# A graph attention layer on one core: 500 units of 100 nodes become 32 chains of 448 units of up to 128 nodes

**Trace summary.** The page is one execution under the profiler, slowest core; times in us unless marked ns, Lnnn a source line. Parts: engine busy times, 40 slices in busy tenths (PEclk is TensorE's granted clock), DMA queues, the critical chain, the costliest instruction groups (busy, mean ns, idle before and its releaser), DMA issues.

```text
span 742.5 us, 22145 instructions
## 1 busy us (share of the span) xinstructions
PE 659.2 (89%) x5575; PEld 584.2 (79%) x5575; DVE 598.1 (81%) x2578; ACT 580.8 (78%) x1676; POOL 493.4 (66%) x521
## 2 busy tenths in 40 slices
PE   1026988999999989999989999989999999999986
PEld 1015977988987878888978898877988988888854
DVE  3134667989988978999988989778999999989793
ACT  0015987998888978999969999877999999889632
POOL 3577777777777777777777777765777777772000
PEclk9999997999998998999999999989999999999998
DMA  1445777587776877777767778757777887786233
GB/s 32 67 115 136 175 166 170 121 187 184 179 184 159 186 181 163 177 177 180 177 160 181 179 184 188 183 134 163 190 184 181 185 192 183 175 187 163 71 89 77
DMA packets 211713, 118.14 MB, mean 159 GB/s; under 512 B 86619, under 2 KB 203388, under 8 KB 211568
## 3 DMA queue, kind: packets, MB, share of 16 engines
q1 hardware_dynamic: 194672, 82.96, 45.7%
q0 software_dynamic: 16896, 33.58, 21.4%
HBM read 89.68 MB, written 26.76 MB: 157 GB/s over the span
## 4 chain that ended last, share of the span: by engine, by line
PE 48%; SPq 19%; DMA 11%; issue 8%; DVE 8%; ACT 3%; POOL 2%; ACTq 0%; DVEq 0%; POOLq 0%
PE p_out L1214 10%; PE p_out L1217 9%; PE p_h L1234 9%; SPq L649 7%; PE p_att L1257 6%; PE p_src L1265 4%; DMA xs<-in_x_dram,idx 4%; PE p_att L1252 3%; SPq L646 3%; PE p_node L1270 3%; DMA xn<-in_x_dram 2%; SPq L636 2%; PE p_h L1240 2%; SPq L708 2%; SPq L655 2%
## 5 line engine op out<-in xcount | busy, mean ns | idle before, releaser
L748 POOL DMA_INDIRECT xs<-in_x_dram,idx x500 | 477.7, 955 | 163.8 <-issue 144.7
L1126 ACT ACTIVATE rs<-xs,negmean 128x128 f32<-128x128 f32 x500 | 160.7, 401 | 109.2 <-DVE negmean L879 104.0
L1217 PEld LDWEIGHTS p_out<-v,mask 128*100 128x100 f32 x944 | 121.5, 172 | 65.0 <-issue 64.4
L865 DVE BATCH_NORM_STATS2 moments<-xs 128x6 f32<-128x128 f32 x500 | 133.6, 282 | 43.6 <-DMA xs<-in_x_dram,idx 32.5
L1130 ACT ACTIVATE rn<-xn,negmean 100x128 f32<-100x128 f32 x500 | 158.9, 396 | 0.0
L1234 PE MATMUL p_h<-w_h,rsT 128*128 128x132 f32 x1000 | 143.6, 290 | 9.6 <-ACT efT L1163 9.6
L869 DVE BATCH_NORM_STATS2 moments<-xn 100x6 f32<-100x128 f32 x500 | 121.5, 277 | 35.0 <-DMA xn<-in_x_dram 34.5
L1234 PEld LDWEIGHTS p_h<-w_h,rsT 128*128 128x128 f32 x1000 | 130.9, 202 | 10.2 <-issue 10.2
L1214 PE MATMUL p_out<-xn,ident 100*100 100x512 f32 x236 | 132.0, 642 | 4.7 <-ACT o L1149 4.6
L1217 PE MATMUL p_out<-v,mask 128*100 128x128 f32 x944 | 127.3, 279 | 0.0
L1257 PE MATMUL p_att<-w_tgt,rnT 128*100 128x4 f32 x1000 | 108.3, 231 | 0.0
(11 more groups left out here) (122 smaller groups left out, 756.7 us busy)
## 6 DMA issues: line engine op xcount, KB each, us to landing
xn<-in_x_dram SPq DMA_DIRECT2D x125, 200.0 KB
out_dram<-o SPq DMA_DIRECT2D x125, 200.0 KB
ef<-in_edge_attr_dram SPq DMA_DIRECT2D x500, 32.0 KB
rel_row<-relative_node_scratch SPq DMA_DIRECT2D x125, 100.0 KB
xs<-in_x_dram,idx POOLq DMA_INDIRECT x500
same_as_before_scratch<-hs SPq DMA_DIRECT2D x4, 252.0 KB
flags<-same_as_before_scratch SPq DMA_DIRECT2D x25, 40.3 KB
hs<-in_dst_dram SPq DMA_DIRECT2D x1, 195.3 KB
```

What stands on the lines that cost most here:

```text
L748: gp.indirect_dma_start(out=xs[:, s.at % GB, i, :], out_offset=None, in_=x, in_offset=bass.IndirectOffsetOnAxis(ap=idx[:, b, u:u + 1], axis=0)
L865: nc.vector.bn_stats(flat[:, u, 0, :], xs[:, s.at % GB, i, :]).then_inc(stats_raw, 1)
L1126: last = nc.scalar.activation(rs[:, s.at % SHORT, i, :], xs[:, s.at % GB, i, :], ACT.Relu, scale=2.0, bias=negmean2[:, s.at % SHORT, i, 0:1])
L1217: last = nc.tensor.matmul(sums_bank[0:NT, i, :], mask[:, s.at % SHORT, i, :], v[:, s.at % SHORT, i, :], start=False, stop=i == GU - 1)
```

**Timings so far.**

| what | value |
|---|---|
| median of 3 runs | 740.16 us (739.91 to 742.71) |
| the profiled execution's own time | 744.2 us |
| its span | 742.5 us |
| mean granted TensorE clock | 0.964 |
| PE, matmul | 659.2 us busy, 89% of the span |
| DVE | 598.1 us, 81% |
| ACT | 580.8 us, 78% |
| POOL | 493.4 us, 66% |
| DMA moved | 118.14 MB, mean 159 GB/s |

**Computes.**

```python
h = jnp.maximum(_layernorm(x, axis=-1), 0.0)             # x: (50000, 128)
h = (h @ W_node.T).reshape(num_nodes, H, HD)             # H, HD = 4, 32
e = (edge_attr_64 @ W_edge.T).reshape(num_edges, H, HD)
att = jnp.sum(jnp.concatenate([h[src], h[tgt], e], axis=-1) * a, axis=-1)
att = jnp.where(att > 0, att, 0.2 * att)
m = jnp.maximum(jax.ops.segment_max(att, tgt, num_segments=num_nodes), 0.0)
ex = jnp.exp(att - m[tgt])
denom = segment_sum(ex, tgt) + (num_edges - deg)[:, None] * jnp.exp(-m)
w = ex / denom[tgt]
h_prime = segment_sum(w[:, :, None] * h[src], tgt)
return x + h_prime.reshape(num_nodes, H * HD)
```

**Change tried.** 32 chains of consecutive nodes advance together, each 1,563 nodes long (one of them starts 16 nodes earlier). In each of 14 rounds a chain takes one unit of up to 128 nodes: as many as the 128 edges from its first open edge cover in all four chains of a group; the 14th round takes the last 88 nodes of each chain, whose edges are found ahead of time. The start searches two edges per chain in spans of 1,024 destinations. A round's windows of sources and destinations are gathered by two indirect DMAs while the rounds before are computed, and VectorE works out from them how far each chain advances. A step is four units as before, 112 steps in all, and the program is written out without loops. The softmax is done once per round, for 32 units. Moments are taken for two units in one instruction. In even steps x is still added by TensorE and the sum copied by ScalarE, in odd steps VectorE adds x to the sums and writes the output tile. The products of the targets' logits, one matmul of three bfloat16 parts per unit, become three that accumulate in PSUM. Outputs of neighbouring units of a chain overlap where a unit advances by less than 128 nodes. The store and load of relative node rows is done for two steps at a time.

```diff
     P = 128
-    NT = 100
-    UNITS = N // NT
+    C = 32
     GU = 4
-    STEPS = UNITS // GU
-    GB = 5
-    BU = GU * GB
-    BATCHES = STEPS // GB
+    GB = C // GU
...
-    LONG = 4 * GB
-    BR = LONG // GB
-    SHORT = 4
...
-    TURNED, TURNED_OUT, MULTIPLIED, HELD, WEIGHED, SUMMED = 0, 1, 2, 3, 3 * GB, 3 * GB + 1
-    COPIED, STORED = SUMMED + 1, SUMMED + 2
+    PITCH = -(-N // C)
+    SHIFT = PITCH * C - N
+    BETWEEN = 88
+    CHAIN = PITCH - BETWEEN
+    LEFT = P - BETWEEN
+    LAST = ROUNDS - 1
+    SPAN, REACH = 1024, 512
+    SORTED = 100
+    MULTIPLIED, HELD, WEIGHED, SUMMED, ADDED, STORED = 2, 3, 17, 18, 19, 20
...
+        def copied(s):
+            return s % 2 == 0
+        def wait_outputs(engine, steps):
+            wait(engine, out_copied, (steps + 1) // 2)
+            wait(engine, out_added, steps // 2)
...
             def load_nodes(s):
...
+                r, _ = part(s)
+                wait_outputs(sp, s - XN + 1)
+                if r == LAST:
+                    at = group_base(s % GB) + CHAIN
+                    sp.dma_start(xn[0:BETWEEN, s % XN, :, :], x_rows[at:at + BETWEEN, :, :]).then_inc(node_loaded[s % NL], 16)
+                else:
+                    sp.wait_ge(starts_ready, r + 1)
+                    sp.load([node_register], starts[0:1, r, s % GB, 4:5])
+                    at = sp.snap(node_register, min_val=0, max_val=rows - P)
+                    sp.dma_start(xn[:, s % XN, :, :], x_rows[bass.ds(at, P), :, :]).then_inc(node_loaded[s % NL], 16)
...
+            def store_windows(r):
+                sp.wait_ge(relbf_ready, r + 1)
+                sp.dma_start(rel_scratch[r].rearrange("(u e) -> u e", u=BU), rel_bf[:, r % 2, :]).then_inc(rel_stored, 16)
+                sp.wait_ge(same_ready, r + 1)
+                sp.dma_start(flag_scratch[r], same[:, r % 2, :].unsqueeze(1).broadcast_to([BU, H, P + 1])
+                             ).then_inc(flags_stored, 16)
...
+            def fetch(r):
+                gp.wait_ge(first_ready, min(r, LAST - 1) + 1)
+                wait(gp, srcf_ready, r - 1)
+                wait(gp, rel_ready, r - 1)
+                if r == 0:
+                    gp.wait_ge(pad_stored, 32)
+                gp.sem_inc(windows_begun, 1)
+                gp.indirect_dma_start(out=src_win[:, r % 2, :], out_offset=None, in_=src.rearrange("(e a) -> e a", a=1),
+                                      in_offset=bass.IndirectOffsetOnAxis(ap=first_i[:, r:r + 1], axis=0)
+                                      ).then_inc(src_windows[r % 2], 16)
+                gp.indirect_dma_start(out=dst_win[:, r % 2, :], out_offset=None, in_=pad_scratch.rearrange("(e a) -> e a", a=1),
+                                      in_offset=bass.IndirectOffsetOnAxis(ap=first_i[:, r:r + 1], axis=0)
+                                      ).then_inc(dst_windows[r % 2], 16)
...
+            fetch(0)
+            for s in range(STEPS):
+                if s == 1:
+                    fetch(1)
+                if s % GB == 2 and 2 <= s // GB + 1 < ROUNDS:
+                    fetch(s // GB + 1)
+                gather(s)
...
+            def arrive(r, n):
+                slot = r % 2
+                if n == 0:
+                    dve.wait_ge(src_windows[slot], 16 * (r // 2 + 1))
+                    wait(dve, src_turned, r - 1)
+                    nc.vector.tensor_copy(src_winf[:, slot, :], src_win[:, slot, :]).then_inc(srcf_ready, 1)
+                elif n == 1:
+                    dve.wait_ge(dst_windows[slot], 16 * (r // 2 + 1))
+                    wait(dve, rel_turned, r - 1)
+                    if 1 <= r < LAST:
+                        dve.wait_ge(advance_steps, 4 * r)
+                    nc.vector.tensor_scalar(rel[:, slot, :], dst_win[:, slot, :], node0[:, r:r + 1], None, ALU.subtract
+                                            ).then_inc(rel_ready, 1)
+                elif n == 2:
+                    dve.wait_ge(rel_ready, r + 1)
+                    wait(dve, rel_stored, 16 * (r - 1))
+                    nc.vector.tensor_copy(rel_bf[:, slot, :], rel[:, slot, 0:P]).then_inc(relbf_ready, 1)
+                elif n == 3:
+                    wait(dve, flags_stored, 16 * (r - 1))
+                    nc.vector.tensor_tensor(same[:, slot, 1:P], rel[:, slot, 1:P], rel[:, slot, 0:P - 1], ALU.is_equal
+                                            ).then_inc(same_ready, 1)
...
+                elif n == 1:
+                    dve.wait_ge(rel_turned, r + 1)
+                    nc.vector.tensor_copy(rel_col[:, r % 4, :], bank[:, BU:2 * BU]).then_inc(relcol_ready, 1)
+                elif n == 2 and r < LAST:
+                    nc.vector.tensor_reduce(reach[0:1, slot, :], bank[0:1, 2 * BU:3 * BU].rearrange("p (g u) -> p g u", g=GB),
+                                            axis=AX.X, op=ALU.min).then_inc(columns_read, 1)
...
+                        dve.wait_ge(row_steps, 2 * r)
+                    nc.vector.scalar_tensor_tensor(fit[0:1, slot, :], reach[0:1, slot, :], float(P), spare[0:1, r, :],
+                                                   ALU.min, ALU.min).then_inc(fit_steps, 1)
+                elif n == 4 and r < LAST:
+                    nc.vector.scalar_tensor_tensor(unfinished[0:1, slot, :], reach[0:1, slot, :], float(P), remaining[0:1, r, :],
+                                                   ALU.min, ALU.is_lt).then_inc(fit_steps, 1)
+                elif n == 5 and r < LAST - 1:
+                    dve.wait_ge(fit_steps, 2 * r + 2)
+                    nc.vector.scalar_tensor_tensor(taken[0:1, slot, :, :], fit[0:1, slot, :].unsqueeze(2).broadcast_to([1, GB, GU]), 0.0,
+                                                   unfinished[0:1, slot, :].unsqueeze(2).broadcast_to([1, GB, GU]), ALU.max, ALU.mult).then_inc(taken_ready, 1)
...
+            def advance(r, n):
+                slot = r % 2
+                if n == 0:
+                    dve.wait_ge(taken_spread, r + 1)
+                    nc.vector.tensor_copy(taken_col[:, r:r + 1], chain_bank(r, spread=True)[0:C, 3 * BU:3 * BU + 1]
+                                          ).then_inc(taken_read, 1)
+                elif n == 1:
+                    dve.wait_ge(taken_read, r + 1)
+                    nc.vector.tensor_scalar(below[:, :], rel[:, slot, 0:P], taken_col[:, r:r + 1], 0.0, ALU.is_lt, ALU.add,
+                                            accum_out=counted[:, r:r + 1]).then_inc(advance_steps, 1)
+                elif n == 2:
+                    nc.vector.tensor_tensor(node0[:, r + 1:r + 2], node0[:, r:r + 1], taken_col[:, r:r + 1], ALU.add
+                                            ).then_inc(advance_steps, 1)
+                elif n == 3:
+                    dve.wait_ge(advance_steps, 4 * r + 2)
+                    nc.vector.tensor_scalar(first[:, r + 1:r + 2], counted[:, r:r + 1], first[:, r:r + 1], float(E - P),
+                                            ALU.add, ALU.min).then_inc(advance_steps, 1)
+                elif n == 4:
+                    dve.wait_ge(advance_steps, 4 * r + 3)
+                    nc.vector.tensor_copy(first_i[:, r + 1:r + 2], first[:, r + 1:r + 2]).then_inc(advance_steps, 1)
+                elif n == 5:
+                    dve.wait_ge(advance_steps, 4 * r + 4)
+                    dve.sem_inc(first_ready, 1)
...
+                dve.wait_ge(pre, 3)
+                nc.vector.tensor_scalar(span_below[:, :], span_win[:, a, :], base[:, a:a + 1], 0.0, ALU.is_lt, ALU.add,
+                                        accum_out=found[:, a:a + 1]).then_inc(searched, 1)
+                dve.wait_ge(searched, a + 1)
...
+            def statistics(s, small):
+                r, us = part(s)
+                dve.wait_ge(src_gathered[s % XS], 16 * GU * (s // XS + 1))
+                for i in range(0, GU, 2):
+                    q = (us.start + i) // 2
+                    nc.vector.bn_stats(moments[:, r % 2, q, 0, :, :].rearrange("p u m -> p (u m)"),
+                                       xs[:, s % XS, i:i + 2, :].rearrange("p u d -> p d u")).then_inc(stats_raw, 1)
+                    small(i // 2)
+                dve.wait_ge(node_loaded[s % NL], 16 * (s // NL + 1))
...
+            def outputs(s):
+                dve.wait_ge(sums_done, s + 1)
+                wait(dve, out_stored[s % OR], 16 * (s // OR))
+                nc.vector.tensor_tensor(o[:, s % OR, :, :], bank_of_sums(s)[:, :, :], xn[:, s % XN, :, :], ALU.add).then_inc(out_added, 1)
...
-                    dve.wait_ge(z_steps, k(3))
-                    nc.vector.tensor_tensor(z_b[:, :, :], z_a[:, :, :], z_tgt[:, :, :], ALU.add).then_inc(z_steps, 1)
+                    dve.wait_ge(z_steps, 3 * c + 2)
+                    nc.vector.tensor_tensor(z_src[:, :, :], z_a[:, :, :], p_z3[:, c % 2, :, :], ALU.add).then_inc(z_steps, 1)
...
+                small(6)
+                if within(t - WEIGHED):
+                    weigh(t - WEIGHED)
+                small(7)
```

(235 more changed lines are left out.)

1011 lines of the change are left out of this document (494 added, 517 removed).

**Forecast.** The prediction took GpSimd's gathers to bound the kernel, with TensorE just under. It summed 17 us start, 599 us stream, 5 us waits, 10 us lag and 57 us tail to 688 us, range 665 to 718 us.

**Outcome.** Change in run time: -3.0%.

| what | before | changed |
|---|---|---|
| median time | 740.03 us (4 runs) | 717.89 us (714.06 to 721.15, 4 runs) |
| ratio | | 0.970, 95% interval 0.963 to 0.978 |
| span of the profiled execution | 742.5 us | 712.0 us |
| mean granted TensorE clock | 0.964 | 0.934 |
| PE / DVE / ACT / POOL busy | 659 / 598 / 581 / 493 us | 626 / 509 / 503 / 456 us |

The profiled executions are 30.5 us apart, the medians 22.1 us: the one profiled of the changed kernel was its quickest (714.1 us), and the one of the kernel before, at 744.2 us, was slower than its four timed runs.

The account below looks back on a forecast made before the run.

Parts of the forecast that it names:

- GpSimd bounds the kernel: Kernel before: gathers set the time, 500 x 1.25 = 622 us of the 636 us from first to last gather start.
- TensorE at 4.93 us in a step of 5.06 before, and at 5.3 after: TensorE's share of a step: close behind GpSimd before, and 5.3 us after against GpSimd's 5.4 us.
- The three-part product at 0.75 us a step: Targets' logits on TensorE: 844 more small matmuls (500 to 1,344) at 100 ns each, adding 0.75 us per step.
- Wider transposes at 0.1 us: TensorE's transposes in a step: greater width adds 0.1 us.
- The copy of x taken from odd steps, 0.5 us: TensorE in odd steps: loses two partly overlapped passes of 642 ns, saving about 0.5 us per mean step.
- First gather at 17 us: Start: shorter, as four loads, two counts and two gathers replace two gather rounds and eight window gathers; first gather at 17 us.
- 604 us from the first gather to the last: GpSimd's stream: 448 x 1.25 + 26 x 1.51 = 599 us, plus 5 us of waits.
- Lag and tail of 67 us: End: VectorE trails GpSimd by some 10 us, then a tail of about 57 us, down from 69 us.
- The chain from round to round as the way to slower: Round borders: unhidden chain costs some 8 us at each of 13, 104 us in all, making 790 us; slower given 0.05.

**Why the forecast of 688 us had the direction right and more than half of the gain wrong.**

**The main cause: TensorE sets the time in both kernels, and the change cut its steps by a tenth while each step became longer.** From the first turning of source rows to the last it made 124 steps in 649.1 us before (49.0 to 698.1 us) and 111 in 623.6 us after (42.6 to 666.2 us): 5.23 us and 5.62 us each. These 25.5 us and 6.4 us of earlier start, less 1.4 us of a longer tail, make the 30.5 us between the profiled spans.

That it isn't the gathers was shown by leaving out a quarter of them: the changed kernel took 712.5 us instead of 717.9 us (ratios to before of 0.969 and 0.970), with TensorE busy 385.5 and 385.6 us between 200 and 600 us, and the kernel before took 731.8 us instead of 737.0 us. That it is TensorE was shown in the changed kernel by changing its work: 64 of 96 small matmuls a round less took off 12 to 17 us, and 56 copies more added 23 to 28 us. In the kernel before no run took work off TensorE. There it rests on the busy time from 200 to 600 us (389 us, with 354 on VectorE and 353 on ScalarE) and on how far TensorE fell behind the gathers.

**Where the tenth went.** Between those turnings TensorE was busy 617.0 us and paused 32.1 us before, and was busy 587.3 us and paused 36.3 us after. Of the busy time 45 us ran at 1.2 GHz before and 81 us after, and half of each is lost (eight products of rows with the weights took 1.97 us there and 1.07 us at 2.4 GHz). So the work, counted at 2.4 GHz, went from 594 to 547 us, 47 us less, and 22 us of that came back: 18 us through the lower clock and 4 us as pauses.

- *"GpSimd bounds the kernel"*: this step failed. GpSimd had 622 of 636 us of its own before (477.7 us busy and 144.7 us of issue; the 500 x 1.25 of the forecast is 625) and hardly a wait, but TensorE's lag behind it grew from 11.5 to 33 us on the way. A feeder that runs ahead into a deep ring shows no waits until the ring is full; the lag tells who is slower. From 18 us on it grew in four jumps of 5 to 6 us (behind the gathers at 204, 254, 355 and 456 us), each at a pause and a fall of the clock, and shrank by 1 to 3 us between them. So the two engines were close, and these episodes put TensorE behind.
- *TensorE at 4.93 us in a step of 5.06 before, and at 5.3 after, "still just under GpSimd"*: failed too. The 39.5 steps in 200 us behind the 4.93 are a count of gathers (158, four to a step). TensorE itself made 76 steps from 200 to 600 us where GpSimd made 78, so 5.3 us each, and was the slower one already. In the steady rounds of the changed kernel it takes 44.3 us for eight steps, 5.54 us each, where GpSimd's own share is 42.4 us, 5.3 us each. The 44.3 us are 41.0 us of work, 1.7 us lost to 3.4 us of half clock and 1.6 us of pauses; the forecast had no term for the last two. That TensorE's busy time, 5.35 us a step, came near the forecast's 5.3 is luck: the next two terms and the half clock nearly cancel.
- *The three-part product at 0.75 us a step*: mis-sized. 96 small matmuls take 2.4 us in a round (25 ns each), 0.30 us a step, against 0.10 before, so 0.2 us more. With two of the three parts left out, 64 x 14 x 25 ns = 22 us of matmuls, the kernel took 700.7 us, 12 to 17 us less.
- *Wider transposes at 0.1 us*: the transposes were right, but the products with the targets' weights were left out of the sum. They load 128 instead of 100 columns each, at a spacing of 112 instead of 88 ns, which is 0.19 us a step. With the target side 100 wide the kernel took 707.1 us, 11 us less. The loads' rows (172 ns for 100 columns, 199 for 128, while 100 or 128 rows of contraction took 145 and 148 ns) agree with the Trainium skill, "TensorE: Matmul & The Clock Gate", section "LDWEIGHTS (loading the stationary operand)": the time goes by the columns and not by the depth of the contraction.
- *The copy of x taken from odd steps, 0.5 us*: right in size, and the part that the gain hangs on. With x copied by TensorE in every step the kernel took 740.8 to 745.9 us, no better than the 737 us of the kernel before. So the rest of the change, fewer but wider units, brings nothing by itself.
- *First gather at 17 us*: mis-sized by 10 us. It came at 27.1 us, since the four loads of the spans to search landed only after VectorE had waited 12.3 us, to 14.2 us, and the windows of the first round 7 us after their gather began.
- *604 us from the first gather to the last*: 614 us. A window gather cost 1.18 us and not 1.51 us, so GpSimd's own time was 591 us, but it waited 23 us and not 5.
- *Lag and tail of 67 us*: 71 us from the last gather to the end, about right. With 27 and 614 us this is the profiled span of 712 us.
- *The chain from round to round as the way to slower*: it was exposed once, 10 us in the third round. Gathering those windows two steps earlier left the time at 712.2 us (ratio 0.967), since VectorE then waited for the next rows.

What stays open is why the clock falls more often. In the kernel before each of the six falls from 200 to 690 us came in a pause of TensorE of 0.9 to 2.7 us or within 2.1 us behind one. In the changed kernel several of the falls from 68 to 160 us stand beside pauses too (3.9 us up to 84.7 us, 2.8 us up to 91.2 us). That agrees with the Trainium skill, "TensorE: Matmul & The Clock Gate", section "What's actually happening", by which the reduced clock is the default and activity lifts it. From 200 us on it fell once in every round, and there no pause stands close ahead: the last one before the fall at 290.7 us was 0.5 us long and ended at 278.4 us. The 96 small matmuls done in four runs took most of these regular falls away but put others in their place (41 us for 34), so they are not shown to be the cause.

**What to carry to other kernels.**

Before an engine is called the limit, follow one step through the stages at several times: the stage whose lag behind its feeder grows is the limit, however few waits the feeder shows. Count each engine's steps by its own instructions. When units get fewer and wider, price every instruction by its columns, weight loads too, and not by the count of units. Work taken off the limiting engine can pay only in part: 27 us of matmul work less brought 11 us here, as half clock and pauses grew.

**What the runs showed of the hardware that was not expected.**

TensorE's clock fell to 1.2 GHz in the middle of unbroken matmuls. Stretches of one microsecond of the changed kernel, columns as above:

```profile
288.00:289.00 1.00, 1.00 (x47) 1.00 (x44) 0.00 (x0) 1.00 (x4) 0.69 (x2) 1.00 0.89 151
289.00:290.00 1.00, 1.00 (x20) 1.00 (x16) 0.63 (x3) 0.57 (x2) 0.89 (x1) 1.00 0.89 289
290.00:291.00 1.00, 1.00 (x9) 1.00 (x9) 1.00 (x6) 0.00 (x0) 0.81 (x1) 0.87 0.86 244
291.00:292.00 1.00, 1.00 (x7) 1.00 (x6) 0.45 (x4) 0.52 (x2) 0.69 (x2) 0.50 0.54 129
```

PE was busy all of these four microseconds by the profile; it made the 96 small matmuls up to 289.1 us, and at 290.7 us the clock fell, for 3.4 us. The same came in each round from 202 to 601 us. Also, less matmul work came with a lower clock once: with the target side 100 wide the mean was 0.912 to 0.928 in four runs, against 0.928 to 0.935 in the changed kernel's.
